# Edge phase of layer 1: edge vectors laid out by transfers, the normalised rows written by ScalarE, three buffers for y

**Profiler page.** How to read it: one execution, slowest core, us unless ns; L and a number is a source line. 1 busy time by engine, 2 the same in 40 slices (tenths; PEclk the granted TensorE clock), 3 DMA queues, 4 the chain that set the end, 5 groups by cost and what they waited for, 6 DMA issues and landing times. The chain is left out here.

```text
span 3270.6 us, 69576 instructions
## 1 busy us (share of the span) xinstructions
PE 2430.2 (74%) x14998; PEld 2019.6 (62%) x14998; DVE 2586.4 (79%) x9989; ACT 1800.4 (55%) x4904; POOL 2412.9 (74%) x2281
## 2 busy tenths in 40 slices
PE   2312888888848888888848777777777777777776
PEld 1102777777746777777736666666666666666665
DVE  7961555555538999999938999999999999999998
ACT  1201444444424444444426777777777777777776
POOL 6775788888756888888847777777777777777775
PEclk9999999999979999999989999999999999999999
DMA  5851888888854454554555555555555555555553
GB/s 223 357 227 40 199 202 200 202 200 199 201 124 78 83 86 83 86 84 83 85 57 176 174 177 176 174 179 174 176 174 177 177 173 179 173 177 175 176 178 120
DMA packets 401150, 521.96 MB, mean 160 GB/s; under 512 B 174667, under 2 KB 256849, under 8 KB 401105
## 3 DMA queue, kind: packets, MB, share of 16 engines
q1 hardware_dynamic: 317936, 453.21, 42.1%
q0 software_dynamic: 81536, 67.80, 15.2%
q10 hardware_dynamic: 1632, 0.46, 0.1%
HBM read 263.43 MB, written 257.40 MB: 159 GB/s over the span
## 5 line engine op out<-in xcount | busy, mean ns | idle before, releaser
L1305 POOL TENSOR_TENSOR n_rstd<-n_var,n_half 128x4 f32<-128x4 f32 x392 | 396.6, 1012 | 382.9 <-DVE n_var L1461 382.8
L1425 ACT ACTIVATE n_res<-n_z,n_shift,n_rstd 128x160 f32<-128x160 f32 x784 | 343.7, 508 | 276.3 <-DVE n_shift L1497 276.3
L1416 ACT ACTIVATE n_x<-n_y,n_shift,n_rstd 128x160 f32<-128x160 f32 x784 | 343.9, 509 | 140.4 <-DVE n_shift L1497 140.4
L1358 PEld LDWEIGHTS pair<-n1w,n_x1T 128*128 128x128 f32 x2352 | 365.1, 191 | 72.9 <-issue 0.6
L1358 PE MATMUL pair<-n1w,n_x1T 128*128 128x192 f32 (+2 forms) x2352 | 406.8, 323 | 0.0
L1349 PE MATMUL pair<-ident,n_x 128*128 128x128 f32 x980 | 149.4, 283 | 318.9 <-ACT n_x L1416 318.9
L929 POOL DMA_INDIRECT d_agg<-g_total,g_rows x196 | 316.3, 1614 | 86.4 <-issue 69.1
L583 POOL DMA_INDIRECT d_agg<-total,rows x196 | 313.5, 1599 | 86.8 <-issue 48.7
L1358 PE MATMUL pair<-n0w,n_xT 128*128 128x160 f32 (+3 forms) x2352 | 367.7, 307 | 1.8 <-DVE n_y L1471 0.9
L1497 DVE SCALAR_TENSOR_TENSOR n_shift<-n_mv,n_rstd 128x4 f32<-128x4 f32 x392 | 322.5, 823 | 48.9 <-POOL n_rstd L1305 48.9
L1358 PEld LDWEIGHTS pair<-n0w,n_xT 128*128 128x128 f32 x2352 | 330.6, 192 | 12.7 <-ACT n_xT L1407 2.4
(11 more groups left out here) (197 smaller groups left out, 6700.8 us busy)
## 6 DMA issues: line engine op xcount, KB each, us to landing
d_agg<-zero SPq DMA_DIRECT2D x196, 384.0 KB
n_s<-d_agg SPq DMA_DIRECT2D x196, 384.0 KB, 3.0
d_agg<-zero SPq DMA_DIRECT2D x98, 644.0 KB, 3.4
n_s<-d_agg SPq DMA_DIRECT2D x196, 322.0 KB, 4.0
n_x<-in_x SPq DMA_DIRECT2D x196, 320.0 KB, 3.4
out<-n_res SPq DMA_DIRECT2D x196, 320.0 KB, 2.2
d_ybase<-yb SPq DMA_DIRECT2D x98, 160.0 KB
g_yb<-d_ybase SPq DMA_DIRECT2D x98, 160.0 KB
```

The lines of the kernel that those rows point to most:

```text
L1305: pool.tensor_tensor(r[:, q.h, :], v[:, :], half[:, :], ALU.pow).then_inc(s[rs], 1)
L1358: return pe.matmul(o[:, d, c0:c0 + width], xTs[:, chunk * P:chunk * P + P], w[:, at:at + width], start=start, stop=stop, skip_group_check= ...
L1416: ins = act.activation(x1[:, q.h3, j, :], y[:, q.h, j, :], ACT.Identity, bias=shift[:, q.h, j:j + 1], scale=rstd[:, q.h, j:j + 1])
L1425: ins = act.activation(res[:, q.h, j, :], z[:, q.h, j, :], ACT.Identity, bias=shift1[:, q.h, j:j + 1], scale=rstd1[:, q.h, j:j + 1])
```

**Old kernel.**

- median of 3 runs: 3299.34 us (3285.92 to 3300.85)
- profiled execution, its own time: 3272.3 us
- its span: 3270.6 us
- granted TensorE clock, mean: 0.984

**Computes.**

```python
x = _layernorm(x + layer0(...))
h_s = s @ lin1_ws * a / sqrt(64);  h_v = einsum('nci,cd->ndi', v, lin1_wv) * a / sqrt(32)
w = silu(edge_scalars @ fc_w1 / 8) @ fc_w2 / 8
w1, w2, w3, w4, w5 = split(w, [64, 128, 160, 192])
es, ev = h_s[edge_src], h_v[edge_src]
e0, e1 = edge_attr[:, :1], edge_attr[:, 1:4]
m_s1 = w1 * es * e0
m_s2 = w4 * einsum('eci,ei->ec', ev, e1) / 3
m_v1 = (w2 * es)[:, :, None] * e1[:, None, :]
m_v2 = w3[:, :, None] * ev * e0[:, :, None]
m_v3 = w5[:, :, None] * cross(ev, e1[:, None, :]) / 2
agg = segment_sum(concatenate(...), edge_dst)
```

**Modification.** The three copies of `attributes` go: three small transfers write the four attributes and two repeated ones straight into `ye`, now six buffers deep. VectorE no longer writes x1; it computes -mean * ra into `off`, and four ScalarE activations write x1 = y * ra + off, in a new ScalarE stage between `edges_turned` and `summed`. `y` gets a third buffer.

```diff
-        ye = sb("g_ye", [P, 2, 2, 6])
+        ye = sb("g_ye", [P, 6, 2, 6])
-        y = sb("g_y", [P, 2, 2, FEAT])
+        y = sb("g_y", [P, 3, 2, FEAT])
+        off = sb("g_off", [P, 2, 2])
@@ SyncE
-                        sp.wait_ge(s["ye"], q.g - 1)
                         sp.wait_ge(s["eTp"], q.g - 1)
-                    for name, to in (("edge_attr_4", e4), ("edge_attr_64", e64)):
+                    for name, to, c0, n in (("edge_attr_4", ye[:, q.h6, :, 0:4], 0, 4), ("edge_attr_4", ye[:, q.h6, :, 4:6], 1, 2),
+                                            ("edge_attr_64", e64[:, q.h, :, :], 0, 64)):
...
-                passes(sp, PAIRS, [(5, load), (3, load_edges)])
+                passes(sp, PAIRS, [(5, load), (3, load_edges)], 5)
@@ ScalarE
+                def norm(q):
+                    act.wait_ge(s["off"], q.g + 1)
+                    if not first(q, 2):
+                        act.wait_ge(s["xTp"], q.g - 1)
+                    for j in range(2):
+                        for of, c0, n in ((0, S * j, S), (S, 2 * S + VC * j, VC)):
+                            ins = act.activation(x1[:, q.h, c0:c0 + n], y[:, q.h3, j, of:of + n], ACT.Identity,
+                                                 bias=off[:, q.h, j:j + 1], scale=ra[:, q.h, j:j + 1])
+                    ins.then_inc(s["x1"], 1)
-                passes(act, PAIRS, [(6, sources), (1, targets), (1, weights), (2, edges_turned), (-1, summed), (0, mid_turned), (2, network),
+                passes(act, PAIRS, [(6, sources), (1, targets), (1, weights), (2, edges_turned), (2, norm), (-1, summed), (0, mid_turned), (2, network),
                                     (0, scalars_out), (2, turned), (0, equal)], 5)
@@ VectorE
                 def layer0(q):
+                    if not first(q, 3):
+                        dve.wait_ge(s["x1"], q.g - 2)
...
                 def norm(q):
                     dve.wait_ge(s["rstd"], q.u + 1)
+                    if not first(q, 2):
+                        dve.wait_ge(s["x1"], q.g - 1)
-                    dve.tensor_tensor(ra[:, :], rstd[:, q.h, :], ...).then_inc(s["ra"], 1)
+                    dve.tensor_tensor(ra[:, q.h, :], rstd[:, q.h, :], ...).then_inc(s["ra"], 1)
                     dve.wait_ge(s["ra"], q.g + 1)
-                    if not first(q, 2):
-                        dve.wait_ge(s["xTp"], q.g - 1)
-                    for j in range(2):
-                        for of, c0, n in ((0, S * j, S), (S, 2 * S + VC * j, VC)):
-                            ins = dve.tensor_scalar(x1[:, q.h, c0:c0 + n], y[:, q.h, j, of:of + n], mv[:, q.h, j, 0:1],
-                                                    ra[:, j:j + 1], ALU.subtract, ALU.mult)
-                    ins.then_inc(s["x1"], 1)
-
-                def attributes(q):
-                    dve.wait_ge(s[f"ein{q.h}"], (q.u + 1) * 32 + 32 * last(q))
-                    dve.tensor_copy(ye[:, q.h, :, 0:3], e4[:, q.h, :, 1:4])
-                    dve.tensor_copy(ye[:, q.h, :, 3:5], e4[:, q.h, :, 1:3])
-                    dve.tensor_copy(ye[:, q.h, :, 5:6], e4[:, q.h, :, 0:1]).then_inc(s["ye"], 1)
+                    dve.scalar_tensor_tensor(off[:, q.h, :], mv[:, q.h, :, 0], -1.0, ra[:, q.h, :], ALU.mult,
+                                             ALU.mult).then_inc(s["off"], 1)
-                passes(dve, PAIRS, [(1, attributes), (1, product), (2, norm), (4, layer0), (0, vectors_out)])
+                passes(dve, PAIRS, [(1, product), (2, norm), (4, layer0), (0, vectors_out)])
```

More of the change, by code:

```diff
@@ L808, in edges1 @@
         half = sb("g_half", [P, 4])
-        e4 = sb("g_e4", [P, 2, 2, 4])
         e64 = sb("g_e64", [P, 2, 2, 64])
-        ye = sb("g_ye", [P, 2, 2, 6])
+        ye = sb("g_ye", [P, 6, 2, 6])
         al = sb("g_al", [P, 2])
-        y = sb("g_y", [P, 2, 2, FEAT])
+        y = sb("g_y", [P, 3, 2, FEAT])
         stats = sb("g_stats", [P, 2, 6])
@@ L817, in edges1 @@
         rstd = sb("g_rstd", [P, 2, 2])
-        ra = sb("g_ra", [P, 2])
+        ra = sb("g_ra", [P, 2, 2])
+        off = sb("g_off", [P, 2, 2])
         x1 = sb("g_x1", [P, 2, 2 * FEAT])
@@ L844, in edges1 @@
         sump3 = sump[:, 0:2 * AGG1].rearrange("p (j n) -> p j n", j=2)
-        names = ("passed half a2 idx in0 in1 yin0 yin1 ein0 ein1 pad al y st mv var rstd ra x1 ye xTp eTp xT eT f h1p h1 wp wa wb m0 m1 "
+        names = ("passed half a2 idx in0 in1 yin0 yin1 ein0 ein1 pad al y st mv var rstd ra off x1 xTp eTp xT eT f h1p h1 wp wa wb m0 m1 "
                  "dot dots m2 ca cc m3 midTp mid3Tp midT mid3T msgp msgs msg qy eqs sump total0 rows sc0 sc1").split()
@@ L875, in load_edges @@
                         sp.wait_ge(s["pad"], 1)
-                    for name, to in (("edge_attr_4", e4), ("edge_attr_64", e64)):
+                    for name, to, c0, n in (("edge_attr_4", ye[:, q.h6, :, 0:4], 0, 4), ("edge_attr_4", ye[:, q.h6, :, 4:6], 1, 2),
+                                            ("edge_attr_64", e64[:, q.h, :, :], 0, 64)):
                         if last(q):
                             e = 2 * (PAIRS - 1) * P
-                            sp.dma_start(to[:, q.h, 0, :], t[name][e:e + P, :]).then_inc(s[f"ein{q.h}"], 16)
-                            sp.dma_start(to[0:TAIL, q.h, 1, :], t[name][e + P:EDGES, :]).then_inc(s[f"ein{q.h}"], 16)
-                        else:
-                            v = t[name][bass.ds(q.g * (2 * P), 2 * P), :].rearrange("(j p) c -> p j c", j=2)
-                            sp.dma_start(to[:, q.h, :, :], v).then_inc(s[f"ein{q.h}"], 16)
-                passes(sp, PAIRS, [(5, load), (3, load_edges)])
+                            sp.dma_start(to[:, 0, :], t[name][e:e + P, c0:c0 + n]).then_inc(s[f"ein{q.h}"], 16)
+                            sp.dma_start(to[0:TAIL, 1, :], t[name][e + P:EDGES, c0:c0 + n]).then_inc(s[f"ein{q.h}"], 16)
+                        else:
+                            v = t[name][bass.ds(q.g * (2 * P), 2 * P), c0:c0 + n].rearrange("(j p) c -> p j c", j=2)
+                            sp.dma_start(to, v).then_inc(s[f"ein{q.h}"], 16)
+                passes(sp, PAIRS, [(5, load), (3, load_edges)], 5)
             @block.gpsimd
@@ L906, in pad @@
                     if last(q):
-                        pool.wait_ge(s["ye"], q.g - 1)
-                        pool.memset(e4[:, q.h, 1, :], 0.0).then_inc(s["pad"], 1)
+                        pool.wait_ge(s["msg"], q.g - 5)
+                        pool.memset(ye[:, q.h6, 1, :], 0.0).then_inc(s["pad"], 1)
                 def root(q):
@@ L948, in turn_edges @@
                 def turn_edges(q):
-                    pe.wait_ge(s[f"ein{q.h}"], (q.u + 1) * 32 + 32 * last(q))
+                    pe.wait_ge(s[f"ein{q.h}"], (q.u + 1) * 48 + 48 * last(q))
                     if not first(q, 1):
@@ L1095, in layer0 @@
                     for j in range(2):
-                        ins = dve.scalar_tensor_tensor(y[:, q.h, j, :], agg[:, q.h, j, 0:FEAT], al[:, j:j + 1],
+                        ins = dve.scalar_tensor_tensor(y[:, q.h3, j, :], agg[:, q.h, j, 0:FEAT], al[:, j:j + 1],
                                                        yb[:, q.h, j, :], ALU.mult, ALU.add)
@@ L1100, in layer0 @@
                     for j in range(2):
-                        ins = dve.bn_stats(stats[:, j, :], y[:, q.h, j, :])
+                        ins = dve.bn_stats(stats[:, j, :], y[:, q.h3, j, :])
                     ins.then_inc(s["st"], 1)
@@ L1115, in norm @@
                     dve.wait_ge(s["rstd"], q.u + 1)
-                    dve.tensor_tensor(ra[:, :], rstd[:, q.h, :], k["a_src"][:, bass.ds(q.g * 2, 2)], ALU.mult).then_inc(s["ra"], 1)
+                    if not first(q, 2):
+                        dve.wait_ge(s["x1"], q.g - 1)
+                    dve.tensor_tensor(ra[:, q.h, :], rstd[:, q.h, :], k["a_src"][:, bass.ds(q.g * 2, 2)], ALU.mult).then_inc(s["ra"], 1)
                     dve.wait_ge(s["ra"], q.g + 1)
-                    if not first(q, 2):
-                        dve.wait_ge(s["xTp"], q.g - 1)
-                    for j in range(2):
-                        for of, c0, n in ((0, S * j, S), (S, 2 * S + VC * j, VC)):
-                            ins = dve.tensor_scalar(x1[:, q.h, c0:c0 + n], y[:, q.h, j, of:of + n], mv[:, q.h, j, 0:1],
-                                                    ra[:, j:j + 1], ALU.subtract, ALU.mult)
-                    ins.then_inc(s["x1"], 1)
-                def attributes(q):
-                    dve.wait_ge(s[f"ein{q.h}"], (q.u + 1) * 32 + 32 * last(q))
-                    dve.tensor_copy(ye[:, q.h, :, 0:3], e4[:, q.h, :, 1:4])
-                    dve.tensor_copy(ye[:, q.h, :, 3:5], e4[:, q.h, :, 1:3])
-                    dve.tensor_copy(ye[:, q.h, :, 5:6], e4[:, q.h, :, 0:1]).then_inc(s["ye"], 1)
+                    dve.scalar_tensor_tensor(off[:, q.h, :], mv[:, q.h, :, 0], -1.0, ra[:, q.h, :], ALU.mult,
+                                             ALU.mult).then_inc(s["off"], 1)
                 def product(q):
```

(8 more changed lines are left out.)

**Outcome.** Change in run time: +14.3%.

The changed kernel takes 3757.44 us (median of 4, 3746.83 to 3772.5) against 3292.63 us before (median of 4): a ratio of 1.1428, 95% interval 1.1389 to 1.1468. It is 465 us slower. The forecast was 3635 us, with a range of 3540 to 3710: the direction held, the size did not, and the range missed.

What follows compares the result with a forecast made beforehand. The prediction took a ring of waits through VectorE, ScalarE and TensorE to bound layer 1's edge stage: 5.0 + 0.4 + 1.6 + 3.45 + 0.1 gives 10.5 us against 7.0, about 340 us over 98 pairs, so 3635 us (3540 to 3710).

Steps and rivals of the forecast that it cites:

- the ring: Layer 1's edge stage: VectorE, ScalarE and TensorE steps follow one another per pair, 10.5 us against 7.0, losing about 340 us.
- That relieving VectorE buys almost nothing: Layer 1's edge stage: taking some 1.9 us of VectorE's work from a 7.0 us pair gains little, as GpSimd has hardly any slack.
- The forecast's 1.9 us: VectorE's work that the change was said to take from each pair of layer 1's edge stage.
- The way to the other side: ScalarE's new stage doesn't hold up `mid_turned`; GpSimd alone sets about 6.9 us per pair, 3285 us; chance of faster 0.04.
- That the small transfers are harmless: Layer 1's edge stage: the small transfers were said to lie off the cycle of waits; no size given.
- the fourth term: From the start of `summed` to the end of `scalars_out` in a pass, 3.45 us, read from the trace before the change.
- The other terms together: Rest of a pass: 5.0 us to the last product, 0.4 for `ra` and `off`, 1.6 for four activations, 0.1 for handovers.
- slack in the longer pass: GpSimd, whose scatter now starts behind the activations, was said to have time to spare in the lengthened pass; no size given.

**Why the prediction had the cause right and the size wrong.**

**Main cause.** ScalarE's new stage waits for VectorE's `off` of the same pass, which comes behind `product`, and it stands in ScalarE's list ahead of the copies that TensorE needs for the output matmuls. That strings VectorE, ScalarE and TensorE into one ring of waits per pair, and the pause it leaves TensorE lowers TensorE's clock, which stretches the ring again. Of the 465 us some 300 are the ring and some 160 the clock: with spare matmuls in TensorE's pause the kernel took 303 us more than before. Moving the new stage behind the copies, with all its work kept, took the kernel from a ratio of 1.1428 to one of 1.0014 (0.9993 to 1.0035): 3314 us, with 3315 us for the kernel before on the same chip. The activations alone, in their first place and without the small transfers, took 3785 us there (1.1404).

**That relieving VectorE buys almost nothing: borne out, by less relief than was counted.** The argument was that GpSimd fills its 7.0 us per pair with two scatters, two gathers, the gaps before them and a root. With the edge vectors by transfers alone VectorE was busy some 0.3 us less per pair, with the new stage moved some 0.9 us less, and the times were 1.0001 and 1.0014 of the time before. The forecast's 1.9 us is the sum of durations of instructions that overlap. In the trace before, the four that write x1 have durations that sum to 1.49 us, and take 1.02 us together:

```profile
1206.03 1.02 DVE L1122 TENSOR_SCALAR g_x<-g_y,g_mv,g_ra 128x64 f32<-128x64 f32 x4
```

GpSimd waited for another engine for 4.3 us of 400 in the one kernel and not at all in the other, where its rows and gaps filled 400.9 us of 400. That GpSimd is the one limit is read from its rows; a kernel with less work for GpSimd was not tried, and with the new stage moved a ring through the copy of xT took 6.96 us in the pass read, hardly less than GpSimd's 7.1.

**The way to the other side.** The forecast had named a kernel in which the new stage doesn't hold up `mid_turned`, and given it 3285 us, 14 less than before. The kernel with the stage moved is that kernel, and gained nothing.

**That the small transfers are harmless: borne out** within 0.2%, by the same 1.0001 (0.9981 to 1.0022).

**The ring: borne out.** The forecast summed it to 10.5 us per pair, from 5.0 to the last product, 0.4 for `ra` and `off`, 1.6 for the activations, 3.45 from the copy to total to the end of `scalars_out`, and 0.1 of handovers. A pass of 11.72 us of the changed kernel shows 5.10, 0.26, 1.49, 4.93 and next to nothing for the handovers. With TensorE's pause filled by spare matmuls, at a mean granted clock of 0.98, a pair took 10.22 us, and the kernel 303 us more than before, where the forecast had said about 340.

The Trainium skill, "ScalarE: Activation LUTs", under "What ACT_TABLE_LOAD costs", gives an activation 186 ns and 0.833 ns per column, some 93 ns more for each per-partition pointer operand, and an overlap of about 93 ns back to back. By that an estimate for two of 64 and two of 96 columns, each with two such operands (`off` and `ra`), is 1.48 us, and the trace has 1.49.

**The step that failed** is the fourth term: "from the start of `summed` to the end of `scalars_out` 3.45, as 1207.54 - 1204.09". It was read where TensorE ran at full clock, and carried over unchanged. The ring leaves TensorE idle for 4.0 us in each pass, the granted clock of 1100 to 1500 us falls from 1.00 to 0.79, and the output matmuls after the pause run at 0.50 to 0.59, where 0.50 is 1.2 GHz: the term measures 4.93 and 4.44 us in turn, 4.68 on average. The pair took 11.84 us where the terms sum to 10.55, 1.29 more, and 1.23 of that is this term.

The other terms together, 7.1 in the forecast, measured 7.16, but they fit by two errors that cancel. The low clock stretches their matmuls too, in every second pass above all: passes end about 11.7 and 12.2 us apart in turn. With TensorE's pause filled they measured 6.66, so the forecast had them 0.4 too long. Filling the pause gave back 11.84 - 10.22 = 1.62 us per pair, 1.12 in the fourth term and 0.50 in the others, 157 us for the stage, and the kernel was 166 us faster than the one with the activations alone on the same chip, although TensorE did more. That is more than the 122 us by which the forecast of 3635 fell short; without the clock's part it would have been 30 to 40 us too high.

The Trainium skill, "TensorE: Matmul & The Clock Gate", under "What's actually happening", says of TensorE's clock that "the default state is throttled, and activity releases the throttle". The trace agrees: 1.00 granted before the 4.0 us pause, 0.50 behind it.

**A smaller slip.** The forecast gave GpSimd slack in the longer pass. In the changed kernel it has it; but with the pause filled VectorE waited 0.73 us for GpSimd's root in every second pass. That is part of the 10.22 us.

**What to carry to other kernels.**

Before moving work to an engine with idle time, write down what the new stage waits for in the same pass, and what stands behind it in that engine's list: here 1.5 us of work placed one group of stages too early cost 465 us, and placed behind the copies it cost nothing. If a change makes TensorE wait in every pass, price the matmuls behind the wait from rows at the lower clock as well, and let the range hold both. Don't add up durations of neighbouring rows of one engine before looking whether they overlap in the timeline. When two engines are near full, look at the second one's rows before expecting anything from relieving the first.

**What the runs showed of the hardware.**

Spare matmuls made a kernel faster: nine of 128x192 per pass, in a pause that went from 4.00 to 1.88 us, raised the granted clock of 1100 to 1500 us to 0.98, where it had been 0.79 without them, and left the kernel 166 us faster than the one with the activations alone, which has the same ring, on the same chip. A second small transfer per pair, two floats for each row, came with 26,577 packets more in the whole kernel (427,727 against 401,150); with VectorE's three copies gone at the same time, it left the time at 1.0001 of before.

On GpSimd a gather of 128 rows took about 1.0 us and a scatter 1.60 to 1.62 us, and before each the engine sat idle for some 0.3 us: two of each and half a root of 1.05 us about fill the 7.06 us of a pair before the change.
